# Both layer norms normalised on ScalarE, and the next chunk's statistics taken at the chunk's head

### Which function is being tuned?

```python
def _layernorm(x, eps=1e-05):
    return (x - mean(x)) / jnp.sqrt(var(x) + eps)

# cross attention, 16 heads of 16
q = (inp1 @ Wq.T + bq); k = (inp2 @ Wk.T + bk); v = (inp2 @ Wv.T + bv)
s = softmax(einsum('blhd,bmhd->blmh', q, k) * SCALE, axis=2)
res = einsum('blmh,bmhd->blhd', s, v) / sqrt(sum(s * s, axis=2))[..., None]

# expert choice feed-forward: each of 8 experts takes its 1024 best tokens
scores = softmax(xt @ Wr); G, idx = top_k(scores.T, 1024)
X_e = gelu(xt[idx] @ W1 + b1) @ W2 + b2
out = zeros.at[idx].add(G[..., None] * X_e)

x = x + xattn(_layernorm(x), ctx)
x = x + ffn(_layernorm(x))
```

### Which lines change?

Both normalisations move from VectorE, where a tile was one subtract-and-multiply, to ScalarE, where a tile is one activation `Identity` with scale rstd and bias -mean*rstd. GpSimd makes the bias: one product ahead of rstd's steps, one behind them. ScalarE does the second norm in slots 1 and 2 and the first norm in slots 8 to 11. VectorE takes the first statistics of chunk g+2 at the head of chunk g, ahead of the low halves of the queries, instead of behind the maxima; GpSimd makes the rstd of it behind the first quad's squares.

```diff
--- before.py
+++ after.py
@@ -187,6 +187,9 @@
         idle = sb("idle", [P, 1], f32, att)
         eps = sb("eps", [P, TPC], f32, att)
         minus_half = sb("minus_half", [P, TPC], f32, att)
+        minus_one = sb("minus_one", [P, TPC], f32, att)
+        minus_mean = sb("minus_mean", [P, 2, TPC], f32, att)
+        shift = sb("shift", [P, 2, TPC], f32, att)
         ctxT = sb("ctxT", [P, KD, L2 + P], f32, att)
         xc = sb("xc", [P, 2, TPC, D], f32, att)
         xr = sb("xr", [P, TPC, D], f32, att)
@@ -397,7 +400,7 @@
             negmaxT_ready: 2, m_stacked[0]: 32, m_stacked[1]: 32, score_full: 48, exp_done: 48, sq_done: 32,
             av_done: 8, o_copied: 8, ot_ready: 8, rs_ready: 2, res_ready: 2, x1_ready: 2,
             ln2_stats: 2, ln2_rstd: 2, x2n_ready: 2, x2T_ready: 4, x1_stored: 32,
-            x2n_stored: 32, dve_step: DVE_STEPS, pool_step: 4,
+            x2n_stored: 32, dve_step: DVE_STEPS, pool_step: 8,
         }.items()} | {"quads": 2 * NQUAD}
 
 
@@ -613,6 +616,26 @@
                 act.activation(vst[:, :, :], filled[:, :].rearrange("p (a e) -> p a e", a=2),
                                ACT.Copy).then_inc(v_staged, 1)
 
+            def normalise(k, t, to, src, done):
+
+                last = act.activation(to[:, t, :], src[:, t, :], ACT.Identity,
+                                      bias=shift[:, k, t:t + 1], scale=rstd[:, k, t:t + 1])
+                if t == TPC - 1:
+                    last.then_inc(done, 1)
+                    tally.add(done)
+
+            def first_norm(parity, t):
+                if t == 0:
+                    tally.next(ln1_rstd)
+                normalise(0, t, xn, xc[:, parity], xn_ready)
+
+            def second_norm(t):
+                if t == 0:
+                    tally.next(ln2_rstd)
+                    tally.wait(x2n_stored, tally.n["x2n_stored"])
+                    tally.add(x2n_stored, 16)
+                normalise(1, t, x2n, x1, x2n_ready)
+
             def norm_turned():
                 for d in range(KD):
                     act.activation(xnT[:, d, :], take(d)[:, :], ACT.Copy).then_inc(xnT_ready, 1)
@@ -668,6 +691,8 @@
                                take(0)[:, P:2 * P].rearrange("p (t e) -> p t e", e=32)[:, :, 0:NE],
                                ACT.Copy).then_inc(logits_ready, 1)
 
+            for t in range(TPC):
+                first_norm(0, t)
             act.wait_ge(first_in, 16 * FIRST_LOADS)
             project_keys()
             project_values()
@@ -680,6 +705,8 @@
             act.wait_ge(late_in, 16 * LATE_LOADS)
             act.activation(cb[:, :], osb[:, 0, 0, 0:B_ALL], ACT.Copy)
             maxima()
+            for t in range(TPC):
+                first_norm(1, t)
 
             def chunk(b, g, parity, has):
                 for slot in range(3 * NQUAD):
@@ -695,6 +722,11 @@
                             norm_turned()
                         if slot == 1:
                             queries()
+                    if has["route"] and slot in (1, 2):
+                        for t in (0, 1) if slot == 1 else (2, 3):
+                            second_norm(t)
+                    if has["load"] and slot >= 8:
+                        first_norm(parity, slot - 8)
                     if has["route"] and slot == 3:
                         route_turned()
                     if has["finish"] and 4 <= slot < 4 + TPC:
@@ -1127,7 +1161,8 @@
                 for s in events:
                     tally.wait(s, tally.n.get(s.name, 0))
 
-            def statistics(k, src, done):
+            def statistics(k, src, done, taken):
+                so_far(taken)
                 for t in range(TPC):
                     step(dve.bn_stats(bn[:, k, t, :], src[:, t, :]))
                 settle()
@@ -1136,23 +1171,11 @@
                     last = dve.bn_aggr(mv[:, k, t, :], bn[:, k, t, :])
                 last.then_inc(done, 1)
                 tally.add(done)
-
-            def normalise(k, to, src, rstd_sem, done):
-                tally.next(rstd_sem)
-                for t in range(TPC):
-                    last = dve.tensor_scalar(to[:, t, :], src[:, t, :], mv[:, k, t, 0:1],
-                                             rstd[:, k, t:t + 1], ALU.subtract, ALU.mult)
-                last.then_inc(done, 1)
-                tally.add(done)
+                tally.add(taken)
 
             def first_statistics(parity):
                 tally.next(xc_in[parity], 16)
-                statistics(0, xc[:, parity], ln1_stats)
-
-            def first_norm(parity):
-                so_far(xnT_ready)
-                normalise(0, xn, xc[:, parity], ln1_rstd, xn_ready)
-                tally.add(xnT_ready, KD)
+                statistics(0, xc[:, parity], ln1_stats, ln1_rstd)
 
             def keys():
                 tally.next(khi_ready, KD)
@@ -1254,7 +1277,7 @@
                 tally.add(res_ready)
 
             def residual():
-                so_far(res_ready, x1_stored)
+                so_far(res_ready, x1_stored, x2n_ready)
                 tally.next(xr_in, 16)
                 dve.tensor_tensor(x1[:, :, :].rearrange("p t d -> p (t d)"),
                                   res[:, :, :].rearrange("p h d -> p (h d)"),
@@ -1263,17 +1286,11 @@
                 tally.add(x1_ready)
                 tally.add(x1_stored, 16)
                 so_far(x1_ready)
-                statistics(1, x1, ln2_stats)
-
-            def second_norm():
-                so_far(x2n_stored, x2T_ready)
-                normalise(1, x2n, x1, ln2_rstd, x2n_ready)
-                tally.add(x2n_stored, 16)
-                tally.add(x2T_ready, KD)
+                statistics(1, x1, ln2_stats, ln2_rstd)
+                tally.add(x2n_ready)
 
             dve.memset(vmain[:, :, :].rearrange("p h r -> p (h r)"), 0.0)
             first_statistics(0)
-            first_norm(0)
             dve.wait_ge(first_in, 16 * FIRST_LOADS)
             keys()
             dve.wait_ge(kst_clear, 1)
@@ -1286,39 +1303,32 @@
             dve.wait_ge(vrem_const, 1)
             values()
             first_statistics(1)
-            first_norm(1)
 
             def chunk(b, g, parity, has):
-                if has["route"]:
-                    second_norm()
+                if has["load"]:
+                    first_statistics(parity)
                 if has["prepare"]:
                     queries()
                 if has["finish"]:
                     tally.add(av_done, NQUAD)
                 if has["prepare"]:
                     maxima(place_values=(parity == 0 and has["finish"]))
-                if has["load"]:
-                    first_statistics(parity)
                 if has["finish"]:
                     rescale()
-                if has["load"]:
-                    first_norm(parity)
-                    if parity == 0:
-                        keys()
+                if has["load"] and parity == 0:
+                    keys()
                 if has["finish"]:
                     residual()
                 if has["load"] and parity == 0:
                     stage_keys()
 
             every_chunk(tally, chunk)
-            second_norm()
             rescale()
             so_far(rs_ready, x1_ready)
             dve.tensor_tensor(res[:, :, :], ot[:, :, 0:DH],
                               rs[:, :].rearrange("p (h a) -> p h a", a=1)
                               .broadcast_to([P, TPC * H, DH]), ALU.mult).then_inc(res_ready, 1)
             residual()
-            second_norm()
 
 
             attention_over(dve)
@@ -1604,14 +1614,20 @@
                 for s in events:
                     tally.wait(s, tally.n.get(s.name, 0))
 
-            def deviations(k, stats, done):
+            def deviations(k, stats, done, used):
 
                 tally.next(stats)
+                pool.tensor_tensor(minus_mean[:, k, :], mv[:, k, :, 0], minus_one[:, :], ALU.mult)
                 pool.tensor_tensor(veps[:, k, :], mv[:, k, :, 1], eps[:, :], ALU.add)\
                     .then_inc(pool_step, 1)
                 tally.next(pool_step)
+                so_far(used)
                 pool.tensor_tensor(rstd[:, k, :], veps[:, k, :], minus_half[:, :], ALU.pow)\
+                    .then_inc(pool_step, 1)
+                tally.next(pool_step)
+                pool.tensor_tensor(shift[:, k, :], minus_mean[:, k, :], rstd[:, k, :], ALU.mult)\
                     .then_inc(done, 1)
+                tally.add(used)
 
             def squares(quad, between=None):
                 tally.wait(av_done, tally.add("quads") - 2)
@@ -1637,24 +1653,26 @@
 
             pool.memset(eps[:, :], EPS).then_inc(logits_ready, PRIMED["logits_ready"])
             pool.memset(minus_half[:, :], -0.5).then_inc(x2T_ready, PRIMED["x2T_ready"])
+            pool.memset(minus_one[:, :], -1.0)
             pool.memset(kst[0][:, :, :].bitcast(f32), 0.0).then_inc(x2n_stored, PRIMED["x2n_stored"])
             pool.memset(kst[1][:, :, :].bitcast(f32), 0.0).then_inc(kst_clear, 1)
```

(15 more changed lines are left out.)

### Where does the old version spend its time?

One profiled execution on the slowest core, in us unless ns is written; L12 is line 12 of the kernel. 1 busy time (PEld: TensorE's weight loads), 2 busy tenths in 40 slices (PEclk: granted clock), 3 DMA queues, 4 the chain that ended last, 5 costly groups with the idle time before them and its releaser, 6 DMA issues.

```text
span 847.7 us, 13806 instructions
## 1 busy us (share of the span) xinstructions
PE 705.3 (83%) x4446; PEld 505.8 (60%) x4446; DVE 633.3 (75%) x1392; ACT 350.1 (41%) x661; POOL 390.6 (46%) x399
## 2 busy tenths in 40 slices
PE   4799889789978989430118999999999999999997
PEld 3344344334443533230016897979889797988987
DVE  4868888888988873579856869596786959778572
ACT  2256646455635556242304435152432515244340
POOL 1145545454545576110052472827447282845515
PEclk9699999899989999755558999999999999999999
DMA  6554462447253530330110362525436242533404
GB/s 164 136 127 105 114 173 79 119 106 193 70 134 78 146 85 16 124 105 0 50 37 14 100 105 64 80 64 119 86 99 103 71 75 61 122 83 99 56 8 44
DMA packets 58693, 76.55 MB, mean 90 GB/s; under 512 B 7168, under 2 KB 46208, under 8 KB 58624
## 3 DMA queue, kind: packets, MB, share of 16 engines
q1 hardware_dynamic: 46368, 59.30, 25.8%
q0 software_dynamic: 12288, 16.79, 11.9%
HBM read 37.79 MB, written 16.78 MB: 64 GB/s over the span
## 4 chain that ended last, share of the span: by engine, by line
PE 68%; DVE 22%; issue 3%; POOL 3%; DMA 2%; ACT 1%; SPq 0%; DVEq 0%; POOLq 0%; ACTq 0%
PE bank L1100 22%; PE bank L1084 22%; PE bank L867 5%; PE bank L886 3%; PE bank L900 3%; DVE above L1394 3%; PE bank L851 3%; PE bank L904 2%; DVE xn L1143 2%; DVE maxes L1215 2%; PE bank L909 2%; PE bank L838 2%; PE bank L1067 2%; PE bank L924 2%; DVE bn L1132 2%
## 5 line engine op out<-in xcount | busy, mean ns | idle before, releaser
L1100 PE MATMUL bank<-w2s,hid 128*128 128x256 f32 x1536 | 193.1, 285 | 3.9 <-issue 3.9
L1100 PEld LDWEIGHTS bank<-w2s,hid 128*128 128x128 f32 x1536 | 186.4, 191 | 7.2 <-issue 6.8
L1084 PE MATMUL bank<-xt,w1s 128*128 128x512 f32 x768 | 188.7, 400 | 0.0
L1624 POOL TENSOR_TENSOR sq<-ex 128x512 f32<-128x512 f32 x128 | 137.7, 1091 | 104.6 <-ACT ex L643 104.5
L1084 PEld LDWEIGHTS bank<-xt,w1s 128*128 128x128 f32 x768 | 142.5, 189 | 32.1
L788 ACT ACTIVATE hact<-bank,b1c 128x512 f32<-128x512 f32 x128 | 88.1, 688 | 107.9 <-DVE hid L1565 55.2
L1215 DVE TENSOR_REDUCE maxes<-bank 128x3 f32<-128x462 f32 (+1 forms) x192 | 102.0, 578 | 27.4 <-PE bank L867 26.9
L1694 POOL TENSOR_TENSOR carrier<-carrier 128x1 f32<-128x1 f32 x72 | 35.9, 498 | 159.6 <-DVE tok_next L1526 118.3
L1714 POOL DMA_INDIRECT out_dram<-y,tok_now x64 | 99.9, 1561 | 13.8 <-issue 11.2
L1565 DVE TENSOR_TENSOR hid<-hact,hid 128x512 fp32r<-128x512 f32 x128 | 94.4, 737 | 1.2
L643 ACT ACTIVATE ex<-bank 128x512 f32<-128x512 f32 x128 | 72.7, 592 | 45.7 <-PE bank L886 45.2
(11 more groups left out here) (174 smaller groups left out, 928.4 us busy)
## 6 DMA issues: line engine op xcount, KB each, us to landing
qs<-qhi SPq DMA_DIRECT2D x64, 128.0 KB, 2.4
w1raw<-w_dram SPq DMA_DIRECT2D x8, 1024.0 KB, 8.1
w2raw<-w_dram SPq DMA_DIRECT2D x8, 1024.0 KB, 5.3
ks<-kst SPq DMA_DIRECT2D x96, 48.0 KB, 1.9
xc<-x_dram SPq DMA_DIRECT2D x8, 512.0 KB, 4.3
qs<-qlo SPq DMA_DIRECT2D x32, 128.0 KB, 2.4
xr<-x_dram SPq DMA_DIRECT2D x8, 512.0 KB, 3.9
out_dram<-x SPq DMA_DIRECT2D x8, 512.0 KB, 4.8
```

The lines of the kernel that those rows point to most:

```text
L1084: last = pe.matmul(HIDB[k % 4][:, :], w1s[a][:, at:at + P], xt[b][:, d, h * CT:(h + 1) * CT], start=(i == 0 and d == 0), stop=(i == 2 and ...
L1100: last = pe.matmul(YB[n % 2][:, 0:D], hid[a][:, m, n * P:(n + 1) * P], w2s[b][:, m * D:(m + 1) * D], start=(m == 0 and i == 0), stop=(m == ...
L1624: pool.tensor_tensor(sq[:, (quad % 2) * 4 + 2 * i + part, :], e, e, ALU.mult)\
```

### How fast was the old version?

| | |
|---|---|
| time, median of 3 | 850.86 us |
| profiled execution's span | 847.7 us |
| busy over the span | PE 83%, VectorE (DVE) 75%, GpSimd (POOL) 46%, ScalarE (ACT) 41% |
| first norm's tile on VectorE, 60 to 350 us | 24 of mean 1162 ns |
| second norm's tile on VectorE, 60 to 350 us | 28 of mean 730 ns |
| statistics, 128x256, one tile / one aggregate | 412 / 156 ns |
| ScalarE activation of 272 columns (ot) | 400 ns |
| rstd on GpSimd (power of 4 columns) | 1201 ns mean |

### Faster or slower?

The kernel now needs 1.6% less time.

The changed kernel took 836.4 us (median of 4 runs, 833.4 to 837.7) against 850.3 us before (849.5 to 850.9), 13.9 us less. The ratio is 0.9835, with a 95% interval of 0.9815 to 0.9856. Forecast were 847.2 us and a range of 841.5 to 853.

The account below looks back on a forecast made before the run. The prediction took VectorE to pace the kernel at each chunk boundary before the router. Its terms, 4.8 + 0.6 + 1.2 - 1.4 - 5.4 - 3.5 = -3.7 us, gave 847.2 us, range 841.5 to 853.

Parts of the forecast that it names:

- The load at the head: Chunk heads: maxima also wait for the x load; 4.8 us lost in chunk 0, 1.4 us gained over two later boundaries.
- The chunks with keys: Two boundaries with keys: load landed in time, VectorE sheds normalisation, maxima start about 2.7 us sooner, 5.4 us for two.
- The last boundary with a normalisation: Last boundary, with no further x load: a gain of 3.5 us.
- The stretch behind the last chunk's maxima: The tail: two more small GpSimd operations cost 0.6 us.
- the 1.2 us put down for all: ScalarE before the router: eight more short activations a chunk, about 0.4 us each, mostly in idle slots; 1.2 us cost.
- The strongest way to the other side: Three exposed heads: x load, competing with key copies, lands after 6 to 8.6 us, adding 6 to 12 us; about 854.

### Why was the prediction wrong: the direction held, the size was off by 10 us?

The forecast was 847.2 us (range 841.5 to 853), a gain of 3.7 us; measured were 836.4 against 850.3 us before, a gain of 13.9.

The main cause of the measured gain is that both normalisations left VectorE, which was the bound at the chunk boundaries, and that with its shorter idle time at the boundaries where the keys are made PE keeps its clock up. With the normalisations moved alone the kernel took 827.6 us, 22.5 us less than the 850.1 before. With spare tiles on VectorE at the places in the chunks where the normalisations had stood, the changed kernel rose from 836.4 to 846.3 us. The other half of the change, the statistics at the chunk's head, cost time: alone it took 853.0 us, 2.9 us more than before, and on top of the moved normalisations 8.8 us.

- *The load at the head.* The forecast said that the next maxima would wait for the x load, 4.8 us lost in chunk 0 and only 0.7 us gained in chunks 2 and 4 each. Measured: chunk 0 lost 5.8 us (VectorE waited 12.0 us for the load), chunks 2 and 4 gained 1.6 and 1.2 us (waits of 4.3 and 4.6 us). Right in mechanism, but not all of chunk 0's loss is the load's. With the statistics put back behind the maxima, chunk 0 still took 31.8 us, against 35.1 with the whole change and 29.4 before: by difference 3.4 us belong to the statistics' place and 2.4 us to the normalisation on ScalarE, for which the forecast had 1.2 us in the whole kernel and none there. PE waited 1.7 us for its tiles instead of 0.6, and the query projections behind them took 5.4 instead of 4.0 us, in part at the low clock. With the whole change the maxima of chunk 0 ran in part at the low clock too (granted 0.83 on average from 53.2 to 69.6 us) and took 16.5 instead of 14.7 us.
- *The chunks with keys.* This is the step that failed: the forecast let the maxima start "about 2.7 us sooner", 5.4 us for two such chunks, and nothing more. The start moved by somewhat more (the stretch up to the end of the low query halves went from 24.9 to 21.7 and from 25.0 to 21.7 us, 3.2 and 3.3 us), but chunks 3 and 5 gained 5.8 and 5.6 us. The other 2.6 and 2.3 us are PE's clock: before, PE stood idle for 4.4 us, then ran at a granted clock of 0.55 on average over 6.9 us, and the maxima took 18.9 and 18.6 us; after, it stood idle for 2.6 us and came back at 1.00, and they took 16.3. The forecast priced an earlier start only and took the maxima behind it as of fixed length; these two chunks are 6.0 of the 10 us that it missed. With spare matmuls in that idle time and nothing else changed the kernel before took 845.0 us instead of 850.1, and the clock there was 1.00. The Trainium skill, "TensorE: Matmul & The Clock Gate", section "HAM oscillation — how this bites in real kernels", has idle gaps of PE bring its clock down. The traces agree: 0.55 behind a gap of 4.4 us.
- *The last boundary with a normalisation.* Forecast 3.5 us, the wait that went away; measured 5.6 us in chunk 6. Again the low clock went with the wait: granted 0.92 over the 20 us of the boundary before, 1.00 after.
- *The stretch behind the last chunk's maxima* was not in the sum but for 0.6 us of small GpSimd operations. It got 1.3 us shorter: PE waited 3.2 us for the second norm's tile before and 0.5 us after, but 1.8 us for exponentials that now stood on ScalarE behind two of these tiles and their wait for GpSimd.
- *ScalarE.* A tile was put at about 0.4 us after an activation of similar width; it takes 0.586 us. That activation had no pointers for scale and bias. By the Trainium skill, "ScalarE: Activation LUTs", section "What ACT_TABLE_LOAD costs", where it prices `ACTIVATE`, 186 ns plus 0.833 ns an element plus about 93 ns for each pointer operand gives an estimate of 585 ns for 256 elements and two pointers; the trace agrees. Against the 1.2 us put down for all, chunk 1, where VectorE is no bound, grew by 0.3 us; what ScalarE cost lay in chunk 0 and behind the last chunk, as said above. The start grew by 1.0 us in the execution profiled, but that is not shown to be ScalarE's: the changed kernel with spare VectorE tiles has the same start and came to its end at 33.51 us, against 33.49 before.
- *The strongest way to the other side*, a load that lands after 6 to 8.6 us, did not come: the median stayed at 4.3 us and the longest was 7.3. The 6 to 12 us given for it add up to 853 to 859 us; the forecast named only the lower end, about 854.

Forecast and measured terms side by side: +4.8 and +5.8 (chunk 0), -1.4 and -2.8 (chunks 2 and 4), -5.4 and -11.4 (chunks 3 and 5), -3.5 and -5.6 (chunk 6), +1.8 and -0.1 (start, chunk 1, tail and ScalarE together). The measured ones, from the profiled executions, sum to -14.2 us before rounding. Those show a further 2.0 us less in routing and experts, which the change does not touch; the same part took 485.6 us in the kernel before with only the statistics moved, against 488.0 and 486.0 here, so a difference of this size comes without the normalisations' move. That the -14.2 us lie near the 13.9 us between the medians is in part chance.

Open is how the gain splits between the first and the second norm.

### What carries over to other kernels?

When a wait of PE for another engine gets shorter or longer, price two things: how much sooner the work behind it starts, and what PE's low clock adds to that work, where the trace shows that the clock falls; at the keys boundaries the second (2.3 to 2.6 us) was nearly as large as the first (3.2 to 3.3 us). Before an operation is moved ahead in an engine's order, look at when its data is sent for: statistics whose load leaves late hold up everything behind them in that order, and moving the normalisations alone was 8.8 us faster than the whole change. A split of a change into its parts shows such a cost where the whole is still a gain.

### What did the runs show of the hardware that had not been expected?

- PE's clock can be kept up with useless work: ten spare matmuls of 204 columns (twenty records, 3.72 us) in the idle time of each of two boundaries took 5.1 us off the kernel, though the clock then stayed low for longer around PE's next wait and that chunk lost 1.2 us.
- Idle times of nearly the same length had different effects. In the changed kernel the clock stayed at 1.00 behind 2.59 us of idle time (keys boundary) and averaged 0.60 over the 4 us behind 2.79 us (head of chunk 2). With the statistics put back it averaged 0.68 over 5.3 us behind 2.59 us at the first keys boundary, and was 1.00 behind 2.87 us at the second. So among these the length of the last idle time alone did not decide; what did stays open.
- The low clock did not always cost much. At the head of chunk 2 in the changed kernel, at 0.91 over the 18 us of its maxima, they took 18.1 us, against 17.9 at 1.00 in the kernel before; in those chunks VectorE also places values for 1.7 us between them.
- The cost of four subtract-and-multiply tiles on VectorE went by the place and not by the operands: at a boundary with keys the real ones took 1.37 us at the head, where GpSimd stood idle, and 4.44 us behind the rescaling, where GpSimd ran its product of 1024 columns and squares; spare ones on constants took 1.37 and 4.45 us at the same places, and at a head where GpSimd ran squares the real ones took 3.53 us. The Trainium skill, "GPSIMD Engine Reference", section "Specifications", has GpSimd's SBUF interfaces shared with VectorE, with contention for VectorE instructions that run in a 2-port mode or read two SBUF inputs. The trace agrees that the two engines slow each other, 4.44 against 1.37 us; which mode these tiles ran in no run shows. With the normalisations on ScalarE, its tiles kept to 584 to 602 ns wherever they stood.
